# Graph network kernel: source numbers unpacked in group order, score and shift sent to the edges as three bf16 parts, and five instead of four of 32 rows chosen on chip in the convolutions

### Which function is being tuned?

```python
h = jnp.maximum(_layernorm(x, axis=-1), 0.0)
x = x + _L0_gnn_ref(h, L0_gnn_W, L0_gnn_b, edge_weight, src, dst)
...
x = x + _L1_gnn_ref(h, edge_attr_16, ..., src, dst)
...
x = x + _L2_gnn_ref(h, edge_index, edge_attr_8, ...)
...
x = x + _L3_gnn_ref(h, L3_gnn_W, L3_gnn_attn_l, L3_gnn_attn_r, L3_gnn_bias, src, dst)

# L0, three times:
msgs = edge_weight[:, None] * ht[edge_col]
agg = jax.ops.segment_sum(msgs, edge_row, num_segments=N_NODES)
# L1 and L3:
e = _leaky_relu(el[src] + er[dst])
ex = jnp.exp(e - emax[dst])
rst = jax.ops.segment_sum((ex / denom[dst])[:, None] * z[src], dst, num_segments=n)
# L2:
msg = relu(concat([x[src], x[dst], edge_attr]) @ W1 + b1) @ W2 + b2
```

### What does the change do?

1. Convolutions: five of 32 columns are chosen on chip, so a chunk has 27 gathers instead of 28. The compared code rows are 640 wide instead of 512, a tile takes five products instead of four, they are made in 10 steps of five tiles (13 of four before), and the ring of one-hot tiles has six slots instead of eight. The finished rows are taken at step 11 instead of 13, in three reductions instead of two.
2. First convolution: the source numbers are unpacked from a second load of the packed rows that is already in group order, one transfer a chunk, and no longer copied by 16 small ones. The packed rows are fetched two chunks ahead instead of five, and the table is stored from another buffer, without a copy.
3. Attention: score and shift are split into three bf16 parts each, and go to the edges in four bf16 products with 6 columns; VectorE splits the shift (two more small operations an item) and adds the parts (one more). The one-hot operand has a ring of four instead of two.

```diff
-AHEAD = 5
-ON_CHIP = 4
+AHEAD = 2
+ON_CHIP = 5
-SLOTS = 8
+SLOTS = 6
+TILES_C = 5
...
# gathers
-                            for c in range(2):
+                            for c in range(1 if kind == GCN and q == fetched(n) - 1 else 2):
...
# VectorE, convolutions
                 def tile_hots(i, u):
-                    for tile in range(u * TILES_A_STEP, min((u + 1) * TILES_A_STEP, T)):
+                    for tile in range(u * TILES_C, min((u + 1) * TILES_C, T)):
                         need(v, tile_used, j + max(tile - SLOTS + 1, 0))
                         v.tensor_scalar(tile_hot(tile), code, float(tile), None, ALU.is_equal).then_inc(tile_ready, 1)
...
+                    got = ps_rows[2][:, 0:3 * D].rearrange("p (s k c) -> p s c k", s=1, k=3)
+                    at = ds((i & (RING - 1)) * (2 * BODY) + (2 * BODY - ON_CHIP), 1)
+                    v.tensor_reduce(G[:, at, 0:D], got, AX.X, ALU.add).then_inc(taken[2], 1)
...
-                    if on_chip and u == 13:
+                    if on_chip and u == 11:
                         take_rows(i)
...
# TensorE, convolutions
                         for c in range(ON_CHIP):
-                            o = pe.matmul(ps_rows[c // 2][:, c % 2 * 3 * D:(c % 2 + 1) * 3 * D],
+                            k, at = row_place(c)
+                            o = pe.matmul(ps_rows[k][:, at:at + 3 * D],
                                           tile_hot(tile)[:, c * P:(c + 1) * P],
                                           table_parts[:, tile, :, :].rearrange("p k c -> p (k c)"),
...
# first convolution
-                def to_groups(i):
-                    first = items_of(a, FIRST_OF, i, 0, 2 * NG - 2)
-                    need(a, src_in, i * (16 * BODY))
-                    for q in range(BODY):
-                        a.dma_start(SRC[:, ds(i * (2 * BODY) + 2 * q, 2)],
-                                    SRCI[:, bass.ds(first[q], 2)]).then_inc(src_in, 16)
+                def fetch_groups(j):
+                    need(a, src_made, j)
+                    a.dma_start(group_rows, packed[:, ds(j * (2 * BODY), 2 * BODY), :]).then_inc(group_in, 16)
...
+            def sources(j):
+                v.wait_ge(group_in, j * 16 + 16)
+                need(v, src_made, j)
+                words = group_rows[:, :, SRC_AT].bitcast(I32)
+                own.count(v.tensor_scalar(itmp[:, 0, :], words, P - 1, None, ALU.bitwise_and))
+                own.count(v.tensor_scalar(itmp[:, 1, :], words, 7, None, ALU.logical_shift_right))
+                own.wait()
+                v.scalar_tensor_tensor(SRC[:, ds(j * (2 * BODY), 2 * BODY)], itmp[:, 0, :], float(TP), itmp[:, 1, :],
+                                       ALU.mult, ALU.add).then_inc(src_made, 1)
...
# attention: VectorE
                 def shift(g, r, u):
-                    v.scalar_tensor_tensor(pair[:, r, 1:2], last, first, sr["a2"][:, r:r + 1],
-                                           ALU.max, ALU.min).then_inc(shift_ready, 1)
+                    v.scalar_tensor_tensor(now, last, first, sr["a2"][:, r:r + 1], ALU.max, ALU.min).then_inc(last_made, 1)
+                    yield
+                    v.wait_ge(last_made, g + (kb + 1))
+                    v.tensor_tensor(rest, now, upper(now), ALU.subtract).then_inc(split_made, 1)
+                    yield
+                    v.wait_ge(split_made, g + (kb + 1))
+                    v.tensor_tensor(words6[:, r, 6:7], rest, upper(rest), ALU.subtract).then_inc(shift_ready, 1)
+                    yield
...
                 def exponents(g, r):
                     v.wait_ge(of_edge, g + (kb + 1))
-                    v.tensor_tensor(u_[:, r, :], EL[:, r, :], nodes_of[:, 0, :], ALU.add).then_inc(e_done, 1)
+                    v.tensor_reduce(both[:, r % 2, :, :], ps_e[r % 2][:, 0:6 * CA].rearrange("p (s n k) -> p s n k", n=2, k=3),
+                                    AX.X, ALU.add).then_inc(e_done, 1)
                     yield
                     v.wait_ge(e_done, e0 + 1)
+                    v.tensor_tensor(u_[:, r, :], EL[:, r, :], both[:, r % 2, :, 0], ALU.add).then_inc(e_done, 1)
+                    yield
...
# attention: ScalarE and TensorE
-                    need(a, of_edge, g + (kb - 1))
-                    a.activation(OHT_A[:, r % 2, :, :], ps_m[r % 2][:, :].rearrange("p (s c) -> p s c", s=CA),
+                    need(a, of_edge, g + (kb - 3))
+                    a.activation(OHT_A[:, r % 4, :, :], ps_m[r % 2][:, :].rearrange("p (s c) -> p s c", s=CA),
...
                     for c in range(CA):
-                        o = pe.matmul(ps_e[r % 2][:, 2 * c:2 * c + 2], OHT_A[:, r % 2, c, :], pair[:, r, :], start=True, stop=True)
+                        o = pe.matmul(ps_e[r % 2][:, 6 * c:6 * c + 6], OHT_A[:, r % 4, c, :], upper6[:, r, 1:7, 1], start=True, stop=True)
```

More of the change, by code:

```diff
@@ L75 @@
 LN_EPS = 1e-5
-assert 7 * KC <= CA * NA + 2 * NG + BODY * 2 * D8 + COLS * ROW and RING_A * 2 * BODY * ROW <= COLS * ROW + 2 * TP * D + TP * ROW
+assert RING_A * 2 * BODY * ROW <= COLS * ROW + 2 * TP * D + TP * ROW
 assert STEPS_N % 2 == 1 and KC % (2 * BODY) == 0 and NCH % RING == 1
@@ L294, in build @@
         ps_ty = [bank[6], bank[1]]
-        ps_code = bank[4]
+        ps_code = [bank[4][:, c * P:(c + 1) * P] for c in range(4)] + [bank[1][:, 0:P]]
         ps_rows = [bank[2], bank[3], bank[7], bank[0]]
@@ L346, in build @@
         tile_ready, tile_used = sem("tile_ready"), sem("tile_used")
-        taken = [sem(f"taken{k}") for k in range(ON_CHIP // 2)]
+        taken = [sem(f"taken{k}") for k in range(3)]
         GCN, ATT, MLP = "gcn", "att", "mlp"
@@ L431, in need_rows @@
         def need_rows(eng, n, quad, u, i):
-            if u % 4 == 2 or (u == 0 and isinstance(i, int)):
-                eng.wait_ge(rows_here, (quad[(u + 2) // 4 if u else 0] & 1023) + (ROWS_BEFORE[n] + 1))
+            if u % 4 == 1 or (u == 0 and isinstance(i, int)):
+                eng.wait_ge(rows_here, (quad[(u + 3) // 4] & 1023) + (ROWS_BEFORE[n] + 1))
         def ds(start, size):
@@ L507, in rows_of @@
                         for q in range(BODY // 2 * h, end):
+                            if PLAN[n][0] == GCN and q == end - 1 and h == 1:
+                                sp.wait_ge(gathered[LANDS[n]][q], i * 16 + (landed(n) // 2 + 16))
+                                continue
                             sp.wait_ge(gathered[LANDS[n]][q], i * 32 + (landed(n) + 32))
@@ L581, in _, with upper @@
             own = Own(v, dve_done)
+            def upper(word):
+                return word.bitcast(BF16)[:, 1:2]
             asked = [0]
@@ L887, in attributes, with choose @@
                     move(E8S[:, r, :], e8_flat[:, u, :]).then_inc(el_ready, 1)
-                def choose(i):
+                def choose(i, made=None):
                     need(v, code_spread, i + n * (NCH + 1))
@@ L893, in choose @@
                     if n == 0:
-                        v.wait_ge(src_in, i * (16 * BODY) + 16 * BODY)
+                        v.wait_ge(src_made, made)
                     move(chosen[:, :], SRC[:, ds(at, ON_CHIP)]).then_inc(chosen_ready, 1)
@@ L1015, in step @@
                     if on_chip and u == 10:
-                        choose(i + 1)
-                    if on_chip and u == 13:
+                        choose(i + 1, body.made(i))
+                    if on_chip and u == 11:
                         take_rows(i)
@@ L1063, in run_pass @@
                 body.quad = None
+                body.made = lambda i: i + 2
                 if kind == GCN:
-                    choose(0)
+                    choose(0, 1)
                 if kind == MLP:
@@ L1092, in run_pass @@
                 unpack(AHEAD)
+                sources(AHEAD)
                 for u in range(BODY):
                     body(u, 0, True)
+                ops = UNPACK_OPS + SOURCE_OPS
                 at0 = own.n
-                with v.Fori(1, ITER - AHEAD) as i:
-                    own.n = (i - 1) * UNPACK_OPS + at0
+                with v.Fori(1, NCH - AHEAD) as i:
+                    own.n = (i - 1) * ops + at0
                     unpack(i + AHEAD)
+                    sources(i + AHEAD)
                     body(None, i, True)
[L1100 to L1103, removed]
+                at0 = at0 + ops * (NCH - AHEAD - 1)
+                body.made = lambda i: NCH
+                for lo, hi, on_chip in ((NCH - AHEAD, NCH, True), (NCH, ITER - AHEAD, False)):
+                    with v.Fori(lo, hi) as i:
+                        own.n = (i - lo) * UNPACK_OPS + at0
+                        unpack(i + AHEAD)
+                        body(None, i, on_chip)
+                    at0 = at0 + UNPACK_OPS * (hi - lo)
+                own.n = at0
+                with v.Fori(ITER - AHEAD, ITER) as i:
                     body(None, i, False)
@@ L1108, in run_pass @@
                 v.wait_ge(unpacked, 2 * ITER + 1)
+                for h in range(2):
+                    v.wait_ge(e8_out[h], 16 * ITER)
```

(54 more changed lines are left out.)

134 lines of the change are left out of this document (70 added, 64 removed).

### Where does the old version spend its time?

How to read it: one execution, slowest core, us unless ns; L and a number is a source line. 1 busy time by engine, 2 the same in 40 slices (tenths; PEclk the granted TensorE clock), 3 DMA queues, 4 the chain that set the end, 5 groups by cost and what they waited for, 6 DMA issues and landing times. The chain is left out here.

```text
span 19997.7 us, 350673 instructions
## 1 busy us (share of the span) xinstructions
PE 10975.0 (55%) x80168; PEld 10027.4 (50%) x80169; DVE 9351.3 (47%) x37878; ACT 4251.4 (21%) x12450; POOL 10098.4 (50%) x10294
## 2 busy tenths in 40 slices
PE   0000026666566666566665676667555555666668
PEld 0000025555555555556554666666444444666667
DVE  5432224444554444544444444446555555444445
ACT  0000000000000000000001444444444443444445
POOL 3567745555455555355553555551444443555552
PEclk9999867787778778788876555555666666555555
DMA  0000012222111111011100111110111000111110
GB/s 19 20 22 24 24 32 31 31 31 32 26 29 28 27 28 27 20 19 19 19 19 17 20 20 20 20 19 10 20 20 19 19 19 17 20 19 19 19 19 11
DMA packets 973490, 436.40 MB, mean 22 GB/s; under 512 B 731615, under 2 KB 819807, under 8 KB 972418
## 3 DMA queue, kind: packets, MB, share of 16 engines
q0 software_dynamic: 329280, 316.62, 8.2%
q10 hardware_dynamic: 520512, 70.69, 2.1%
q1 hardware_dynamic: 123522, 47.30, 1.0%
HBM read 382.81 MB, written 44.50 MB: 21 GB/s over the span
## 5 line engine op out<-in xcount | busy, mean ns | idle before, releaser
L561 POOL DMA_INDIRECT area<-table,idx x8722 | 8498.6, 974 | 8575.0 <-issue 2300.0
L1868 PE MATMUL bank<-area,OHT 128*128 128x192 bf16 x14700 | 2144.8, 277 | 1865.0 <-DVE OHT L904 1693.5
L1868 PEld LDWEIGHTS bank<-area,OHT 128*128 128x128 bf16 x14700 | 1465.3, 115 | 2089.1 <-DVE OHT L904 1862.8
L1846 PE MATMUL bank<-area,OH 128*128 x9984 | 1909.6, 319 | 964.4 <-issue 480.5
L1846 PEld LDWEIGHTS bank<-area,OH 128*128 128x128 f32 x9984 | 1669.2, 235 | 1146.4 <-issue 1135.5
L974 DVE TENSOR_TENSOR ACC<-ACC,bank 128x64 f32 x2496 | 550.6, 221 | 3426.9 <-PE bank L1846 1728.2
L1936 PEld LDWEIGHTS bank<-pair,OHT 128*128 128x128 f32 x7040 | 1590.2, 331 | 1100.5 <-issue 739.8
L1944 PE MATMUL bank<-ZR,OH 128*128 128x65 f32 x7040 | 1705.7, 421 | 793.9 <-DVE ZR L1180 731.2
L539 POOL DMA_INDIRECT packed<-area,slab_pos x1568 | 1599.6, 1020 | 1012.9 <-DMA slab_pos<-area 509.0
L1936 PE MATMUL bank<-pair,OHT 128*128 128x2 f32 x7040 | 1552.5, 342 | 957.3 <-issue 589.7
L1868 PE MATMUL bank<-area,V 128*128 128x192 bf16 x14112 | 2056.0, 276 | 34.7 <-issue 34.3
(11 more groups left out here) (318 smaller groups left out, 17034.7 us busy)
## 6 DMA issues: line engine op xcount, KB each, us to landing
area<-table,idx POOLq DMA_INDIRECT x8722
area<-packed ACTq DMA_DIRECT2D x440, 64.0 KB
area<-packed ACTq DMA_DIRECT2D x832, 32.0 KB
area<-in_payload SPq DMA_DIRECT2D x98, 256.0 KB
packed<-area,slab_pos POOLq DMA_INDIRECT x1568
SRC<-area ACTq DMA_DIRECT2D x800, 1.0 KB
table<-area SPq DMA_DIRECT2D x6, 1690.0 KB, 5.4
idx<-SRC SPq DMA_DIRECT2D x588, 8.0 KB
```

The source lines that it names most:

```text
L561: pool.indirect_dma_start(out=(GA if kind == ATT else G)[:, slot * 2 * BODY + 2 * q + c, :], out_offset=None, in_=table, in_offset=bass.In ...
L1846: o = pe.matmul(ps_a[r % 2][:, 0:w], OH[:, q, c, :], parts[c], start=c == 0, stop=c == 1)
L1868: o = pe.matmul(ps_rows[c // 2][:, c % 2 * 3 * D:(c % 2 + 1) * 3 * D], tile_hot(tile)[:, c * P:(c + 1) * P], table_parts[:, tile, :, :].re ...
```

### How long did it take before?

| | |
|---|---|
| time, median of 3 | 19970.87 us (19957.64 to 19971.19) |
| the profiled execution: time, span | 19999.52 us, 19997.7 us |
| PE, DVE, POOL, ACT busy | 55%, 47%, 50%, 21% of the span |
| table stores (the first and the last pass start) | 2686.3 us, 16938.4 us |
| gathers in 250 us from 3750 (first convolution) | 136; granted clock 0.80 |
| gathers in 250 us from 6250 (second) | 132; 0.80 |
| gathers in 250 us from 9000 (third) | 136; 0.77 |
| gathers in 250 us from 12000 (first attention) | 143; 0.50 |
| PE busy in 250 us from 13500, after the gathers of that pass | 241.09 us; 0.50 |

### What was expected?

The prediction took the item loop, not gathering, to set the rate in convolutions and attention. Its terms, -400 (attention), +220 (fifth column) and -60 us (first convolution), summed to -240 us, so 19730 us, range 19200 to 20250.

### Faster or slower?

Change in run time: +1.6%.

The changed kernel takes 20280.05 us (median of 8 runs, 20259.61 to 20315.43), the kernel before beside it 19971.03 us (8 runs): a ratio of 1.0157, 95% interval 1.0146 to 1.0168. It is 309 us slower. The profiled execution took 20288.51 us, its span is 20286.7 us.

A forecast was written before the change was run, and what follows sets the result against it.

The forecast's parts named there:

- In attention the item loop sets the rate, so 1.2 us less of TensorE on its path is 0.4 to 0.5 us an item: Attention: items of 6.94 us set the rate; cheaper products less 0.7 us of VectorE work save 400 us over 880 items.
- GpSimd's 142.0 us of waiting for weighted rows: Attention: GpSimd's wait in 500 us for weighted rows, taken as the sign that the item loop sets the rate.
- gathering does not bound: Convolutions: a gather without waits costs about 1.24 us against 1.79 in fact, so the item loop sets the rate.
- The fifth column's 7.3 us a chunk mostly fill waits, and 1.5 us stay, 220 us in all: Convolutions: 49 more products a chunk mostly fill TensorE's waits for one-hot tiles; the rest adds 220 us in 147 chunks.
- One gather fewer a chunk is worth little by itself: Convolutions: as the item loop sets the rate, dropping one gather a chunk gains little; no size given.
- TensorE is in truth saturated in the on-chip steps, and the time is about 20250 us: Convolutions: strongest way to slower, 5 of 7.3 us a chunk stay (735 us); chance of slower in all 0.33.
- 60 us less from the start and the new loading: First convolution: three chunks' unpacking and a table copy less at the start, 16 small transfers a chunk gone.

### Why was the prediction wrong?

The forecast was 19730 us, 240 us faster: 400 us less in the attentions, 220 us more in the convolutions for the fifth column, 60 us less in the start and in the first convolution's loading. Measured were 309 us slower.

**The main cause.** While GpSimd issues gathers in rows, 0.94 us each with 0.30 us between, many of TensorE's signals that a product is done reach the other engines late, and come only when the row is over: attention sums 2.34 us late before and 6.10 us after (medians of 500 us), and 0.01 us late, at the 90th percentile too, where no gathers run. Items are handed from TensorE to VectorE and ScalarE by these signals, and GpSimd goes on by them in turn. So in the convolutions and the attentions the pace was set by gathers and items together, and little of TensorE's work that the change moved showed in it. With the gathers of one convolution and one attention left out, a convolution chunk fell from 50.4 to 30.7 us and an attention item from 7.07 to 4.56 us in the kernel before, and to 36.9 and 3.87 us in the changed one: only there did the cheaper attention products gain, 0.69 us an item. With gathers they gained nothing, and the fifth column's layout made the signal at the end of a convolution chunk 7.9 us late instead of under 1 us (medians). Between the two profiles the three convolutions grew by 242 us and the two attentions by 66; the start gave 20 us back.

**"In attention the item loop sets the rate, so 1.2 us less of TensorE on its path is 0.4 to 0.5 us an item": the step that failed.** The products shrank by more than that, from 1.77 to 0.28 us an item, and TensorE's busy time in 250 us fell from 170.77 to 122.09 us. But items went from 6.93 to 7.12 us while gathers ran; the gain showed only after the gathers, 4.56 to 3.81 us, over the last few dozen items. The forecast read GpSimd's 142.0 us of waiting for weighted rows as proof that TensorE's and VectorE's work held the items. It proved that items held the gathers, not what held the items. ScalarE's and VectorE's waits behind TensorE that the profile could give to nobody ("remote", 118.9 and 110.2 us in 500 us before) were the mark that it was something else:

```profile
L1165 DVE TENSOR_TENSOR e_u<-EL,bank 128x4 f32<-128x4 f32 x72 | 11.0, 153 | 119.0 <-remote 110.2 <-issue 8.0 <-PE bank L1936 0.8
...
L1587 ACT ACTIVATE OHT<-bank,const 128x512 f32<-128x512 f32 x72 | 48.9, 679 | 253.1 <-PE bank L1918 123.6 <-remote 118.9 <-issue 10.2
```

The forecast reads the convolutions in the same way ("gathering does not bound" them), and there a chunk without gathers takes 30.7 us instead of 50.4. Instead of 400 us less the two attentions took 66 us more.

**"The fifth column's 7.3 us a chunk mostly fill waits, and 1.5 us stay, 220 us in all": the size came near by luck, as the reason held for the steps with the products alone.** The three convolutions grew by 242 us, although the new loading in the first should have made them shorter. With four columns put back and the rest of the change kept, the kernel took 1.0040 times the kernel before instead of 1.0157; on one chip the first two convolutions lost 106 and 129 us by the fifth column. The waits for one-hot tiles were filled as forecast, 21.3 us of 500 instead of 81.0, and of a chunk's 16 steps the first 13 became shorter, 36.3 instead of 39.4 us in the first convolution and 35.0 instead of 38.7 us in the second. What grew was the last three, from 12.4 to 18.1 and from 14.7 to 20.9 us, a term that the forecast does not have. With all products in 10 steps, six light steps follow, items run through them, and GpSimd has many gathers allowed at once and issues ten in a row; the signal for the next chunk's codes arrives when the row is over, 7.9 us late (under 1 us before, and with four columns again). Laid over 13 steps, the same products and gathers made it 4.6 us late, and 73 of the 106 and 77 of the 129 us went back. The remaining 33 and 51 us, and 120 us in the third convolution, are those of the fifth column with its smaller ring, less one gather; how they split between work and signals was not measured.

**"One gather fewer a chunk is worth little by itself": not tested.** No run took a gather away without adding a column.

**"TensorE is in truth saturated in the on-chip steps, and the time is about 20250 us", given as the strongest way to slower: its time came, but not by its sum.** In the ten steps with products TensorE was indeed busy 87% of the time in the second and third convolution, where it had been busy 75% over 13 steps. But those steps did not make the chunk longer, and in the other six it was busy 34% and 43%. This way to slower had 735 us more in the convolutions and the gain in attention; measured were 242 us and no gain.

**"60 us less from the start and the new loading": close.** The start is 20.5 us shorter. On another chip the new loading with four columns took 27 us off the first convolution.

**What stays open.** No run separated the issuing of the gathers by GpSimd from the movement of their rows. No run shows what decides whether a signal is held: in the changed kernel's third convolution 826 of the 1379 signals that came within 0.1 us came during the issue of a gather. Nor is it shown why an attention item became 0.19 us longer with less work on TensorE; with gathers the items come in quick runs with long stalls between them (median distance 3.75 us, mean 7.12 us, in 12000 to 12500 us), and 8 gathers instead of 3 begin between a sum's modelled end and its signal (90th percentiles), but that is a reading of the trace alone. And the third convolution's length differs between chips in the same code: with four columns a chunk's end took 8.4 us on one chip, 13.0 us in the kernel before on two others.

### What carries over to other kernels?

Where an engine waits under "remote" behind TensorE, compare the time of the signal with the modelled end of the product before anything on TensorE is made shorter or longer. Leave the suspected traffic out of one pass: the pace that remains is the items' own, and where it is much faster, a gain in the items' work may not show at all while the traffic runs. Where gathers are admitted item by item, it can pay to keep the steps even: a run of light steps turned into a row of ten gathers here, and the wait behind it cost more than the shorter steps saved.

### What did the hardware show that was not expected?

TensorE's signals came up to 12 us after the modelled end (90th percentile of the attention's sums, changed kernel) while indirect gathers of 128 rows ran at 0.94 us each with 0.30 us between, at 0.10 of the DMA engines' time and 19 GB/s; VectorE's and ScalarE's did not (in its third convolution and first attention all 904 waits for them ended within 0.05 us). Of 158 signals over 3 us late in the third convolution, 153 came in the pause after a row of gathers. In the same stretches the profile also loses semaphore events (in 12000 to 12500 us of the kernel before it has 38 for 72 of VectorE's weighted rows), and none where no gathers run. The Trainium skill (SBUF — State Buffer, section SBUF: two separate sides) says that a DMA and a compute engine do not slow each other at SBUF, and that within the engines only VectorE and GpSimd share a port. The runs do not show contention at SBUF's ports either; they show that a pass of TensorE, VectorE and ScalarE goes 1.4 to 1.9 times as fast without the gathers, and for planning that measurement decides. The granted clock in the third convolution was 0.77 in 9000 to 9250 us of the kernel before and 0.89 in 9000 to 9500 us without gathers, with TensorE busy 65% and 88% of the time; in attention it stayed at 0.50, the lower of its two levels, even at 497 of 500 us busy.
